# Running sums over the four columns of a batch: one scan with columns innermost in place of fades and additions column by column

## The chip, the cores and the metric

The kernel runs on one core of a Trainium2 chip. The metric is device time in microseconds (us), the median of several executions. One more execution was taken by the hardware profiler, and all rows below are from it. The engines are called as in the profile: PE (TensorE), DVE (VectorE), ACT (ScalarE), POOL (GpSimd), SP (SyncE). L1852 is line 1852 of the kernel before.

## What is computed

The input is x, 50000 nodes of 256 features, and a list of 62500 edges src, dst, sorted by dst. A graph attention layer with 8 heads of 32 features comes first, then a feed-forward layer over a chosen half of the nodes. The part that matters here is the attention over the edges that don't lead from a node to itself:

```python
q = (h @ Wq + bq).reshape(n, HEADS, HEAD_DIM) * scaling
k = (h @ Wk + bk).reshape(n, HEADS, HEAD_DIM)
v = (h @ Wv + bv).reshape(n, HEADS, HEAD_DIM)
s = jnp.einsum('ehd,ehd->eh', q[row], k[col])
m = jax.ops.segment_max(s, row, num_segments=n)
p = jnp.exp(s - m[row])
denom = jax.ops.segment_sum(p, row, num_segments=n)
attn = p / denom[row]
out = jax.ops.segment_sum(attn[:, :, None] * v[col], row, num_segments=n)
return out.reshape(n, HIDDEN) @ Wo + bo
```

## The kernel before

The program runs through four stages: it sorts the edges, makes a dense pass over all nodes (78 groups and a rest), then comes the edge stage, and at last the feed-forward layer over the chosen nodes. Engines run their own instruction lists, written out by hand; only semaphores order them against each other (wait_ge, then_inc). There is no planner and there are no pools: the order of an engine's list is the order of the code.

In the edge stage each of the 128 partitions holds a run of sorted edges. A batch is B = 4 columns, so 4 edges of every partition, and the stage is a loop over batches, two in each pass (u = 0, 1). For each batch POOL gathers the rows of the edges' two nodes (gather, L630) and later scatters the results (scatter, L647); ACT splits the rows into two halves of 16 bits (e_split, L878), DVE makes the low halves (e_rest, L1791), PE turns them (e_turn, L1140) and multiplies them by the weights (e_proj, L1159), and ACT evicts the products to pc (e_part, L891). DVE works through a batch in this order: e_soft (running maxima, L1811 to L1829), e_gain, e_sums (after ACT's exponential L909), e_values, e_rest for a batch further on, e_rows, e_scores for the next batch (L1799, L1804), e_stats, and L1943, which keeps the state of a partition's first run of edges.

The values of edges that lead to the same node are added as a running sum: state(k) = fade(k) * state(k-1) + weight(k) * value(k), with one fade a head. This is done in e_values, per batch, for columns k = 0 to 3, each of 256 floats that lie next to each other. wv holds the weighted values of the edges and, behind them, the node's own; L1865 makes both in one product of 512 elements. Then fade (L1849), add (L1852), divide (L1855, by the sum of the weights) and whole (L1860, adds the node's own value and tells e_v) run column by column, with dve.drain() wherever a result is read by the next instruction. between() stands for two rows of e_rows (L1887) that are placed between the products and the sums; they are the residual of the batch before. acc is the state, in two buffers u; ex5 holds exponentials, of which ex5[:, 2] are the fades; rec is one over the sum of weights.

Lines of other stages are named below for their access patterns. In the sorting passes L1393 scans 16 x 128 elements, L1438 adds as many that lie one after the other, and L1443 sums over the 16 digits, so that it reads elements that lie 128 floats apart. Behind the edge stage nrm and norm_s are tables of 395 rows with 4 floats each in every partition: L2040 reads nrm[:, :, 2] and writes a contiguous tile, L2044 copies a contiguous tile to norm_s[:, :, k], and L2046 multiplies a contiguous tile by nrm[:, :, 2] into norm_s[:, :, 0]. L1555 and L2170 have contiguous operands only.

Of the kernel before, what the change touches and what calls it, by code (L numbers as in the profile page):

```python
# [10 lines left out]
ACT = mybir.ActivationFunctionType  # L11
# [4 lines left out]
P = 128  # L16
D = 256
HEADS = 8
HD = D // HEADS
# [7 lines left out]
def gnn_ffn_kernel(nc, x, src, dst, Wq, bq, Wk, bk, Wv, bv, Wo, bo, wr, br, w1, b1, w2, b2, out):  # L27
# [34 lines left out]
    B = 4  # L62
# [12 lines left out]
    with ExitStack() as ctx:  # L75
        def sb(name, shape, dt=f32):
            return ctx.enter_context(nc.sbuf_tensor(name, shape, dt))

        def sem(name):
            return ctx.enter_context(nc.semaphore(name))  # L80
# [44 lines left out]
        def room(when):  # L125
            taken.setdefault(when, 0)

            def take(*shape, dt=f32, each=1):
                width = 1
                for n in shape[1:]:  # L130
                    width *= n
                a = taken[when]
                taken[when] += (width + each - 1) // each
                assert taken[when] <= SPACE, (when, taken[when])
                v = space[0:shape[0], a:taken[when]]
                if dt != f32:
                    v = v.bitcast(dt)[:, 0:width]
                names = "abcdef"[0:len(shape) - 1]
                if len(names) > 1:
                    sizes = {n: c for n, c in zip(names, shape[1:])}  # L140
                    v = v.rearrange(f"p ({' '.join(names)}) -> p {' '.join(names)}", **sizes)
                return v
            return take
# [86 lines left out]
        mid = room("mid")  # L230
# [8 lines left out]
        pc = mid(P, 2 * B, PW)  # L239
        prod = mid(P, B, 2 * D)  # L240
        raw = mid(P, 2, B, 2 * HEADS)
        no_self = mid(P, 2, B)
        both = mid(P, 2, HEADS, B)
        sm5 = mid(P, HEADS, B + 1)
        rst5 = mid(P, HEADS, B + 1)
        state = mid(P, 2, SW)
        acc = state[:, :, 0:B * D].rearrange("p u (k d) -> p u k d", k=B)
        dm5 = state[:, :, B * D:].rearrange("p u (s h k) -> p u s h k", s=2, h=HEADS)
        args = mid(P, 3, HEADS, B)
        past = mid(P, HEADS, B)  # L250
        ex5 = mid(P, 3, HEADS, B + 1)
        selfw = mid(P, HEADS, B)
        rec = mid(P, HEADS, B)
        wv = mid(P, B, 2 * D)
        faded = mid(P, 2, D)
        mean_v = mid(P, 2, D)
        outn = mid(P, B, D)
# [13 lines left out]
        head = mid(P, SW)  # L271
        fix = room("fix")
        fix(P, hc_at)
        facc = fix(P, D)
# [6 lines left out]
        tails = fix(P, D + HEADS)  # L281
# [3 lines left out]
        fex = fix(P, 4, HEADS)  # L285
# [11 lines left out]
        pick = sb("pick", [P, B])  # L297
# [57 lines left out]
        aside = sem("aside")  # L355
# [61 lines left out]
        e_ev = sem("e_ev")  # L417
        e_s1 = sem("e_s1")
        e_ex = sem("e_ex")
        e_v = sem("e_v")  # L420
        e_atp = sem("e_atp")
        e_att = sem("e_att")
# [325 lines left out]
        def _(act):  # L748
# [158 lines left out]
            def e_exp(b):  # L907
                act.wait_ge(e_s1, b + 1)
                act.activation(ex5[:, :, :, 1:B + 1], args[:, :, :, :], ACT.Exp, scale=SCALE).then_inc(e_ex, 1)  # L909

            def e_dev(b, v):
                act.wait_ge(e_var, b + 1)
                act.activation(sd_e[:, :], nr[:, v, :, 1], ACT.Sqrt, bias=eps[:, 0:1]).then_inc(e_sd, 1)
# [18 lines left out]
            with act.Fori(0, groups) as i:  # L932
                for u in range(2):
                    b = i * 2 + u
                    n = i * 8 + 4 * u
                    m = i * 4 + 2 * u
# [372 lines left out]
        def _(dve):  # L1309
# [472 lines left out]
            def heads(t):  # L1782
                return t.rearrange("p (h d) -> p h d", h=HEADS)

            def over_heads(t):
                return t.unsqueeze(2).to_broadcast([P, HEADS, HD])
# [8 lines left out]
            def e_scores(n, u, which):  # L1795
                for k in which:
                    dve.wait_ge(e_ev, (n + k) * 3 + 5)
                    s = 4 * u + k
                    dve.tensor_tensor(prod[:, k, :].rearrange("p (a d) -> p a d", a=2),  # L1799
                                      pc[:, s, 0:D].unsqueeze(1).to_broadcast([P, 2, D]),  # L1800
                                      pc[:, s, D:3 * D].rearrange("p (a d) -> p a d", a=2), ALU.mult)
                dve.drain()  # L1802
                for k in which:
                    dve.tensor_reduce(raw[:, u, k, :], prod[:, k, :].rearrange("p (a d) -> p a d", d=HD), AX, ALU.add)  # L1804
                dve.drain()
# [37 lines left out]
                dve.tensor_tensor(ex5[:, 1, :, 1:B + 1], selfw[:, :, :], rec[:, :, :], ALU.mult)  # L1843
                dve.drain()

            def e_values(n, m, u, between):
                def fade(k):
                    prev = acc[:, u, k - 1, :] if k else acc[:, 1 - u, B - 1, :]
                    dve.tensor_tensor(heads(faded[:, k % 2, :]), heads(prev), over_heads(ex5[:, 2, :, 1 + k]), ALU.mult)  # L1849

                def add(k):
                    dve.tensor_tensor(acc[:, u, k, :], faded[:, k % 2, :], wv[:, k, 0:D], ALU.add)  # L1852

                def divide(k):
                    dve.tensor_tensor(heads(mean_v[:, k % 2, :]), heads(acc[:, u, k, :]), over_heads(rec[:, :, k]),  # L1855
                                      ALU.mult)

                def whole(k):
                    dve.wait_ge(e_atp, m + (k // 2 + 1))
                    dve.tensor_tensor(outn[:, k, :], mean_v[:, k % 2, :], wv[:, k, D:2 * D], ALU.add)\  # L1860
                        .then_inc(e_v, 1)

                for k in range(B):
                    dve.wait_ge(e_ev, (n + k) * 3 + 6)
                    dve.tensor_tensor(wv[:, k, :].rearrange("p (s h d) -> p s h d", s=2, h=HEADS),  # L1865
                                      pc[:, 4 * u + k, 3 * D:5 * D].rearrange("p (s h d) -> p s h d", s=2, h=HEADS),
                                      ex5[:, 0:2, :, 1 + k].unsqueeze(3).to_broadcast([P, 2, HEADS, HD]), ALU.mult)
                dve.tensor_tensor(xr[:, u, :, D], pc[:, 4 * u:4 * u + B, 5 * D], cc[:, u, :, 2], ALU.mult)
                fade(0)
                between()  # L1870
                dve.drain()
                for k in range(B):
                    add(k)
                    if k:
                        whole(k - 1)
                    dve.drain()  # L1876
                    divide(k)
                    if k < B - 1:
                        fade(k + 1)
                    dve.drain()  # L1880
                whole(B - 1)

            def e_rows(v, n, which):

                for k in which:
                    dve.wait_ge(e_po, n + (k + 5))
                    dve.tensor_tensor(x1e[:, v, k, 0:D + 1], sort_ps[k % 2][:, 0:D + 1], xr[:, v, k, 0:D + 1],  # L1887
                                      ALU.add).then_inc(e_x1, 1)
# [33 lines left out]
            dve.memset(xr[:, 1, :, :], 0.0)  # L1922
            dve.memset(x1e[:, 0, :, :], 0.0)
            dve.memset(nr[:, :, :, :], 0.0)
            dve.drain()
            e_rest(0, 0)
            e_scores(0, 0, range(2))
# [2 lines left out]
            with dve.Fori(0, groups) as i:  # L1930
                for u in range(2):
                    b = i * 2 + u
                    n = i * 8 + 4 * u
                    e_soft(b, i, u)
                    e_gain(b, u)
                    e_sums(b, u)
                    e_values(n, i * 4 + 2 * u, u, lambda: e_rows(1 - u, n, range(2)))
                    e_rest(i * 2 + (u + 2), u)
                    e_rows(1 - u, n, range(2, B))
                    e_scores(n + 4, 1 - u, range(2))  # L1940
                    e_stats(i, 1 - u)

                    dve.scalar_tensor_tensor(head[:, :], state[:, u, :], is_head[:, ds(b + 1, 1)], head[:, :],  # L1943
                                             ALU.mult, ALU.add)
                    e_scores(n + 4, 1 - u, range(2, B))
# [23 lines left out]
            kept = prod[:, 1, 0:2 * HEADS * B].rearrange("p (s h k) -> p s h k", s=2, h=HEADS)  # L1969
            for s in range(2):  # L1970
                dve.tensor_tensor(kept[:, s], states[:, s], pick[:, :].unsqueeze(1).to_broadcast([P, HEADS, B]), ALU.mult)
            dve.tensor_scalar(facc[:, :], head[:, 0:D], pick[:, 0:1], None, ALU.mult)
            for k in range(1, B):
                dve.drain()
                dve.scalar_tensor_tensor(facc[:, :], head[:, k * D:(k + 1) * D], pick[:, k:k + 1], facc[:, :],
                                         ALU.mult, ALU.add)
            dve.drain()
            dve.tensor_reduce(fz[:, :], heads(prod[:, 0, 0:D]), AX, ALU.add)
# [13 lines left out]
            dve.tensor_scalar(fargs[:, 3, :], fargs[:, 3, :], 0.0, None, ALU.min)  # L1992
            dve.drain().then_inc(x_dve, 1)
            dve.wait_ge(x_act, 3)
            dve.tensor_tensor(heads(tails[:, 0:D]), heads(acc[:, 1, B - 1, :]), over_heads(fex[:, 0, :]), ALU.mult)
            dve.tensor_tensor(tails[:, D:], dm5[:, 1, 0, :, B], fex[:, 0, :], ALU.mult)
            dve.drain().then_inc(x_dve, 1)
            dve.tensor_tensor(heads(ftmp[:, 0:D]), heads(facc[:, :]), over_heads(fex[:, 2, :]), ALU.mult)
# [285 lines left out]
```

## Time and profile before

| what | value |
|---|---|
| median of 3 runs | 3068.36 us (3067.74 to 3070.86) |
| the profiled execution's own time | 3069.56 us |
| its span, first to last instruction | 3067.9 us |
| busy share of the span: PE, DVE, ACT, POOL | 80%, 73%, 58%, 54% |

The span is what the rows below are timed in. A busy share is a mean over stages that are bound by different engines; what the change is worth is read from the edge stage alone, from about 1080 to 1790 us.

### The profile page before, as it was taken

The page shows a single profiled execution, that of the slowest core. Times are in us where ns is not written, and L with a number is a line of the kernel's source. Part 1 is how long each engine was busy: PE and PEld are TensorE (multiplying, and loading weights), DVE is VectorE, ACT ScalarE, POOL GpSimd, SP SyncE. Part 2 cuts the span into 40 slices and gives each one's busy share as a digit, 9 for nine tenths or more (in the row PEclk, how much of TensorE's full clock was granted, in tenths as well). Part 3 has the DMA queues.
Part 4 walks back from the last instruction along what each step waited for, and adds up shares of the span by engine and source line. Part 5 has one row for each costly group of instructions (what it writes and reads, how often), then busy time and mean ns, then how long its engine had stood idle before and what let it go on. Part 6 is the DMA issues. An engine that isn't in the chain of part 4 may idle for free.

```text
span 3067.9 us, 55493 instructions
## 1 busy us (share of the span) xinstructions
PE 2459.8 (80%) x14688; PEld 1573.3 (51%) x14688; DVE 2237.9 (73%) x6768; ACT 1784.8 (58%) x3557; POOL 1656.0 (54%) x1865
## 2 busy tenths in 40 slices
PE   0475778687786599999999921299999999999997
PEld 0132556465565344544455411166676767676765
DVE  7898889899998679999999926555555555555553
ACT  0497668586786577777777710155555454545452
POOL 2577257374671257777777620255555555555552
PEclk9998999898998799999999955599999999999999
DMA  1101657476575412121112000011111111111111
GB/s 58 35 1 18 203 174 246 164 242 219 191 242 179 154 36 59 54 58 56 55 55 57 28 19 14 18 42 49 49 48 50 47 49 48 48 48 50 46 50 33
DMA packets 151026, 252.63 MB, mean 82 GB/s; under 512 B 55288, under 2 KB 108092, under 8 KB 150970
## 3 DMA queue, kind: packets, MB, share of 16 engines
q1 hardware_dynamic: 86776, 157.89, 15.0%
q0 software_dynamic: 59776, 90.68, 10.9%
q10 hardware_dynamic: 4418, 3.42, 0.4%
q8 instruction: 24, 0.39, 0.1%
q14 instruction: 32, 0.26, 0.0%
HBM read 113.03 MB, written 146.28 MB: 85 GB/s over the span
## 4 chain that ended last, share of the span: by engine, by line
PE 40%; DVE 24%; DVEq 11%; ACT 9%; issue 8%; POOL 4%; DMA 3%; POOLq 0%; ACTq 0%; SPq 0%
PE half L1258 25%; PE sort_ps L1258 8%; DVEq L1802 3%; PE sort_ps L1057 3%; ACT space L830 3%; ACT space L808 2%; POOL list L601 2%; DVE space L1799 2%; ACT space L816 1%; DVE space L1855 1%; PE tp_ps L1267 1%; DVEq L1876 1%; DVE space L1804 1%; DVE space L1887 1%; DMA list<-pay_blk,idx_blk 1%
## 5 line engine op out<-in xcount | busy, mean ns | idle before, releaser
L601 POOL DMA_INDIRECT list<-pay_blk,idx_blk x440 | 464.9, 1057 | 191.9 <-issue 99.2
L1258 PE MATMUL half<-w2s,space 128*128 128x256 f16 x4704 | 536.7, 273 | 0.0
L1086 PE MATMUL half<-wvoe,space 128*128 128x258 f32 x1564 | 433.1, 405 | 120.5 <-ACT space L816 75.6
L1258 PEld LDWEIGHTS half<-w2s,space 128*128 128x128 f16 x4704 | 460.3, 98 | 62.4
L1159 PE MATMUL half<-wqkv_s,space 128*128 128x512 f16 (+1 forms) x1956 | 424.2, 354 | 1.4 <-ACT space L969 1.1
L1086 PEld LDWEIGHTS half<-wvoe,space 128*128 128x128 f32 x1564 | 278.8, 198 | 200.2 <-DVE space L1615 135.8
L723 POOL DMA_INDIRECT out<-space x196 | 195.4, 997 | 272.4 <-DVE space L2229 227.7
L630 POOL DMA_INDIRECT space<-hx_t,space x224 | 258.2, 1153 | 126.1 <-issue 66.4
L997 ACT ACTIVATE space<-half,b1s 128x512 f16<-128x512 f32 x196 | 134.8, 688 | 295.7 <-PE half L1258 287.7
L1258 PE MATMUL half<-space,w1s 128*128 128x512 f16 x1176 | 273.6, 383 | 4.8 <-DVE space L2209 3.9
L1258 PE MATMUL sort_ps<-space,w1s 128*128 128x512 f16 x1176 | 269.9, 379 | 0.0
L989 ACT ACTIVATE space<-tp_ps 128x512 f16<-128x512 f32 x98 | 58.4, 597 | 353.0 <-PE tp_ps L1267 353.0
L1159 PEld LDWEIGHTS half<-wqkv_s,space 128*128 128x128 f16 x1956 | 175.7, 99 | 171.0 <-issue 41.5
L2226 DVE SCALAR_TENSOR_TENSOR space<-half,b2s 128x256 f32<-128x256 f32 x196 | 83.3, 425 | 240.7 <-PE half L1258 240.7
L715 POOL DMA_INDIRECT space<-out,space x196 | 199.7, 1019 | 86.9 <-issue 44.9
L715 POOL DMA_INDIRECT space<-norm_t,space x196 | 197.7, 1009 | 59.7 <-issue 59.7
L2218 DVE TENSOR_TENSOR space<-sort_ps,space 128x512 f16<-128x512 f32 x196 | 135.4, 691 | 117.1 <-ACT sort_ps L997 117.1
L891 ACT ACTIVATE space<-half 128x512 f32<-128x512 f32 x324 | 160.5, 527 | 91.2 <-PE half L1159 87.8
L2218 DVE TENSOR_TENSOR space<-half,space 128x512 f16<-128x512 f32 x196 | 135.5, 692 | 103.6 <-ACT half L997 103.5
L808 ACT ACTIVATE space<-space 128x256 f32<-128x256 f32 x391 | 200.6, 598 | 1.7 <-DVE space L1607 1.7
L830 ACT ACTIVATE space<-space 128x256 f32<-128x256 f32 x391 | 199.7, 586 | 2.6 <-DVE space L1635 2.6
L1258 PEld LDWEIGHTS sort_ps<-space,w1s 128*128 128x128 f16 x1176 | 115.2, 98 | 139.1 <-issue 0.6
(505 smaller groups left out, 4922.6 us busy)
## 6 DMA issues: line engine op xcount, KB each, us to landing
hx_t<-space SPq DMA_DIRECT2D x78, 650.0 KB, 3.3
space<-in_x SPq DMA_DIRECT2D x78, 640.0 KB
out<-space SPq DMA_DIRECT2D x78, 640.0 KB
list<-pay_blk,idx_blk POOLq DMA_INDIRECT x440
out<-space POOLq DMA_INDIRECT x308, 2.4
space<-hx_t,space POOLq DMA_INDIRECT x224
space<-out,space POOLq DMA_INDIRECT x196, 2.8
space<-norm_t,space POOLq DMA_INDIRECT x196, 2.4
```

Source lines behind the costliest of these rows:

```text
L601: pool.indirect_dma_start(lists[k % 2], IDX(ap=idx_blk[0:n, u, c:c + 1], axis=0), pay_blk[0:n, u, c:c + 1], None, bounds_check=list_end, o ...
L630: pool.indirect_dma_start(dest[:, u, k, :], None, hx_t, IDX(ap=gidx[:, u, s, k:k + 1], axis=0), bounds_check=table_end, oob_is_err=False)\
L715: pool.indirect_dma_start(dest, None, t, IDX(ap=fidx[:, b, c:c + 1], axis=0), bounds_check=table_end, oob_is_err=False)\
L723: pool.indirect_dma_start(out, IDX(ap=fidx[:, b, c:c + 1], axis=0), fo[:, b % 2, c, :], None, bounds_check=table_end, oob_is_err=False)\
L808: last_ = act.activation(hx[:, u, k, 0:D], xg[:, q, k, 0:D], ACT.Identity, bias=nmr[:, u, k:k + 1], scale=rs[:, u, k:k + 1])
L830: last_ = act.activation(ub[:, u, k, :], x1[:, u, k, 0:D], ACT.Identity, bias=shift[:, u, k:k + 1], scale=gain[:, u, k:k + 1])
L891: act.activation(pc[:, 4 * u + k, a:a + w], ps[:, 0:w], ACT.Copy, scale=1 / WS).then_inc(e_ev, 1)
L997: last_ = act.activation(dest, up_ps[k % 4], ACT.Gelu_apprx_tanh, bias=b1s[:, k:k + 1], scale=1 / WS)
L1086: pe.matmul(ps, ht[:, u, k, c * P:(c + 1) * P], wvoe[:, c, :], start=(c == 0), stop=False)
L1159: last_ = pe.matmul(ps, lhs(p, c), wqkv_s[:, q, c, a:b], start=(k == 0), stop=(k == len(steps) - 1))
L1258: last_ = pe.matmul(ps, lhs(a), rhs(b), start=(n == 0), stop=(n == len(steps) - 1))
L2218: dve.tensor_tensor(fh[:, u, 1, k, :], up_ps[k % 4], fh[:, u, 0, k, :], ALU.subtract)\
```

## The change

Columns become the innermost index of the state: acc is [256, 4] for each partition and buffer, no longer [4, 256], so that the four columns of one feature lie next to each other and the columns of one batch can be summed by one scan instruction that runs along k inside every feature. The scan needs a fade for each element; ACT spreads the fades of columns 1 to 3 over the 32 features of their heads (fades, a new tile, by an activation behind the exponential), and column 0 has the fade 0, set once, so that the scan starts afresh at every feature. The state of the batch before is faded by DVE as before and added into column 0 of wv ahead of the scan. One instruction then divides all four columns and turns them back to column by column (means, which lies in prod), and two of 512 elements add the node's own values (own, a tile of its own). DVE waits for e_v at the end of a batch ahead of e_scores, which overwrites prod.

```diff
-        acc = state[:, :, 0:B * D].rearrange("p u (k d) -> p u k d", k=B)
+        acc = state[:, :, 0:B * D].rearrange("p u (d k) -> p u d k", k=B)
...
-        wv = mid(P, B, 2 * D)
+        wv = mid(P, D, B)
+        own = mid(P, B, D)
+        fades = mid(P, D, B)
...
             def e_exp(b):
                 act.wait_ge(e_s1, b + 1)
                 act.activation(ex5[:, :, :, 1:B + 1], args[:, :, :, :], ACT.Exp, scale=SCALE).then_inc(e_ex, 1)
+                act.wait_ge(e_ex, b + 1)
+                act.activation(fades[:, :, 1:B].rearrange("p (h d) k -> p h d k", h=HEADS),
+                               ex5[:, 2, :, 2:B + 1].unsqueeze(2).to_broadcast([P, HEADS, HD, B - 1]), ACT.Copy)\
+                   .then_inc(e_fade, 1)
...
+            def e_values(b, n, m, u, between):
+                by_head = "p (h d) k -> p h d k"
+                whole = acc[:, u, :, :]
                 for k in range(B):
                     dve.wait_ge(e_ev, (n + k) * 3 + 6)
-                    dve.tensor_tensor(wv[:, k, :].rearrange("p (s h d) -> p s h d", s=2, h=HEADS),
-                                      pc[:, 4 * u + k, 3 * D:5 * D].rearrange("p (s h d) -> p s h d", s=2, h=HEADS),
-                                      ex5[:, 0:2, :, 1 + k].unsqueeze(3).to_broadcast([P, 2, HEADS, HD]), ALU.mult)
+                    s = 4 * u + k
+                    dve.tensor_tensor(heads(wv[:, :, k]), heads(pc[:, s, 3 * D:4 * D]), over_heads(ex5[:, 0, :, 1 + k]),
+                                      ALU.mult)
+                    dve.tensor_tensor(heads(own[:, k, :]), heads(pc[:, s, 4 * D:5 * D]), over_heads(ex5[:, 1, :, 1 + k]),
+                                      ALU.mult)
+                    if k == 0:
+
+                        dve.tensor_tensor(heads(faded[:, 0, :]), heads(acc[:, 1 - u, :, B - 1]),
+                                          over_heads(ex5[:, 2, :, 1]), ALU.mult)
                 dve.tensor_tensor(xr[:, u, :, D], pc[:, 4 * u:4 * u + B, 5 * D], cc[:, u, :, 2], ALU.mult)
-                fade(0)
                 between()
                 dve.drain()
-                for k in range(B):
-                    add(k)
-                    if k:
-                        whole(k - 1)
-                    dve.drain()
-                    divide(k)
-                    if k < B - 1:
-                        fade(k + 1)
-                    dve.drain()
-                whole(B - 1)
+                dve.tensor_tensor(wv[:, :, 0], wv[:, :, 0], faded[:, 0, :], ALU.add)
+                dve.drain()
+                dve.wait_ge(e_fade, b + 1)
+                dve.tensor_tensor_scan(whole.rearrange("p d k -> p (d k)"), fades[:, :, :].rearrange("p d k -> p (d k)"),
+                                       wv[:, :, :].rearrange("p d k -> p (d k)"), 0.0, ALU.mult, ALU.add)
+                dve.drain()
+                dve.tensor_tensor(means[:, :, :].rearrange("p k (h d) -> p h d k", h=HEADS),
+                                  whole.rearrange(by_head, h=HEADS),
+                                  rec[:, :, :].unsqueeze(2).to_broadcast([P, HEADS, HD, B]), ALU.mult)
+                dve.drain()
+                for p in range(2):
+                    dve.wait_ge(e_atp, m + (p + 1))
+                    dve.tensor_tensor(outn[:, 2 * p:2 * p + 2, :], means[:, 2 * p:2 * p + 2, :], own[:, 2 * p:2 * p + 2, :],
+                                      ALU.add).then_inc(e_v, 2)
...
+                    dve.wait_ge(e_v, b * 4 + 8)
+                    dve.sem_inc(aside, 1)
                     e_scores(n + 4, 1 - u, range(2))
...
+            head_k = head[:, 0:B * D].rearrange("p (d k) -> p d k", k=B)
+            dve.tensor_scalar(facc[:, :], head_k[:, :, 0], pick[:, 0:1], None, ALU.mult)
             for k in range(1, B):
                 dve.drain()
+                dve.scalar_tensor_tensor(facc[:, :], head_k[:, :, k], pick[:, k:k + 1], facc[:, :],
                                          ALU.mult, ALU.add)
```

How DVE's list of one batch changes is seen in the instructions that the two programs issue. All of these tiles lie in one large tensor, space, so the names in the rows say little and the lines and sizes count. Before, from the small product behind the four products of 512 elements, up to the second column's division:

```order
L1868 TENSOR_TENSOR space<-space 128x4
L1849 TENSOR_TENSOR space<-space 128x256
L1886 REGISTER_ALU
L1887 TENSOR_TENSOR space<-sort_ps,space 128x257 [waits e_po]
L1886 REGISTER_ALU
L1887 TENSOR_TENSOR space<-sort_ps,space 128x257 [waits e_po]
L1852 TENSOR_TENSOR space<-space 128x256
L1855 TENSOR_TENSOR space<-space 128x256
L1849 TENSOR_TENSOR space<-space 128x256
L1852 TENSOR_TENSOR space<-space 128x256
L1859 ISA
L1860 TENSOR_TENSOR space<-space 128x256 [waits e_atp]
```

The pieces for the last two columns repeat these. Now, at the same place, from the fourth column's two products (L1860 is now wv, L1862 own) to the first of the two sums:

```order
L1860 TENSOR_TENSOR space<-space 128x256 [waits e_ev]
L1862 TENSOR_TENSOR space<-space 128x256
L1868 TENSOR_TENSOR space<-space 128x4
L1889 REGISTER_ALU
L1890 TENSOR_TENSOR space<-sort_ps,space 128x257 [waits e_po]
L1889 REGISTER_ALU
L1890 TENSOR_TENSOR space<-sort_ps,space 128x257 [waits e_po]
L1871 TENSOR_TENSOR space<-space 128x256
L1874 SCALAR_TENSOR_TENSOR space<-space 128x1024 [waits e_fade]
L1877 TENSOR_TENSOR space<-space 128x256x4
L1882 ISA
L1883 TENSOR_TENSOR space<-space 128x512 [waits e_atp]
```

The two rows of e_rows (L1887, now L1890) keep their place between the products and the sums. Behind them the short instructions of 256 elements are replaced by an addition, the scan of 1024 elements (shown as SCALAR_TENSOR_TENSOR), the division of 256 x 4 and two sums of 512.

On ACT one activation comes in between the exponential (L913 now) and the evictions of the next batch (L895 now):

```order
L913 ACTIVATE space<-space 128x24x4 [waits e_s1]
L915 ACTIVATE space<-space 128x256x3 [waits e_ex]
L893 REGISTER_ALU
L894 ISA [waits e_v]
L895 ACTIVATE space<-half 128x512 [waits e_pj]
```

L915 is new; it waits for ACT's own exponential, and all that ACT had behind the exponential moves back by it.

## Rows read from the trace of the kernel before

**Rows 1.** The page: the span of the profiled execution.

```profile
span 3067.9 us, 55493 instructions
```

**Rows 2.** One line's instructions: min/median/max ns, first and last start.

```profile
L1868 DVE TENSOR_TENSOR space<-space x26: 157/159/198, 1102.2 to 1748.4; 128x4 f32<-128x4 f32 x26
```

**Rows 3.** Busy us of each engine, 1100 to 1760 us.

```profile
core 0: us, PE busy (x) PEld busy (x) DVE busy (x) ACT busy (x) POOL busy (x), PEclk, DMA share, GB/s
1100.00:1760.00 660.00, 626.10 (x3583) 329.36 (x3582) 601.89 (x1629) 495.95 (x842) 486.81 (x465) 0.98 0.19 52
```

**Rows 4.** Waits, 1100 to 1760 us: total us, times, longest us.

```profile
ACT space L909 <- DVE space L1829: 44.2, 25, 2.5
PEld tp_ps L1140 <- DVE space L1791: 41.1, 26, 2.3
...
POOL space L630 <- ACT space L900: 34.7, 20, 2.5
...
POOL out L647 <- ACT space L919: 17.3, 11, 2.5
...
DVE space L1811 <- issue: 6.4, 12, 0.6
```

**Rows 5.** DVE in order of time, one batch: start us, us.

```profile
1410.81 2.50 DVE L1865 TENSOR_TENSOR space<-space 128x512 f32<-128x512 f32 x4 [0.17 <-issue]
1413.23 0.16 DVE L1868 TENSOR_TENSOR space<-space 128x4 f32<-128x4 f32 x1
1413.30 0.42 DVE L1849 TENSOR_TENSOR space<-space 128x256 f32<-128x256 f32 x1
1413.64 0.75 DVE L1887 TENSOR_TENSOR space<-sort_ps,space 128x257 f32<-128x257 f32 x2
1414.48 0.42 DVE L1852 TENSOR_TENSOR space<-space 128x256 f32<-128x256 f32 x1
1414.98 0.43 DVE L1855 TENSOR_TENSOR space<-space 128x256 f32<-128x256 f32 x1
...
1420.92 2.35 DVE L1791 TENSOR_TENSOR space<-space 128x1024 f16<-128x1024 f32 x2
```

**Rows 6.** Two lines with scans (columns as in rows 2).

```profile
L1337 DVE TENSOR_TENSOR_SCAN space<-space,zeros x1: 1200/1200/1200, 23.7 to 23.7; 125x500 f32<-125x500 f32 x1
...
L1393 DVE TENSOR_TENSOR_SCAN space<-space x4: 4424/4425/4426, 73.6 to 755.5; - x4
```

**Rows 7.** Groups by line, 1100 to 1760 us: busy us, mean ns.

```profile
L1791 DVE TENSOR_TENSOR space<-space 128x1024 f16<-128x1024 f32 x52 | 61.2, 1218 | 1.2 <-ACT space L878 1.2
...
L891 ACT ACTIVATE space<-half 128x512 f32<-128x512 f32 x204 | 116.9, 597 | 80.2 <-PE half L1159 79.5
...
L878 ACT ACTIVATE space<-space 128x1024 f16<-128x1024 f32 x52 | 52.4, 1067 | 8.9 <-DMA space<-hx_t,space 8.9
```

**Rows 8.** Lines of other stages with and without strided operands (columns as in rows 2).

```profile
L1438 DVE TENSOR_TENSOR space<-space x4: 2293/2293/2294, 84.1 to 764.0; 128x2048 f32 x3, 125x2048 f32 x1
L1443 DVE TENSOR_REDUCE space<-space x4: 3577/3590/3609, 89.0 to 768.8; 128x128 f32<-128x2048 f32 x3, 125x128 f32<-125x2048 f32 x1
L1555 DVE TENSOR_SCALAR space<-cnt_n x1: 346/346/346, 280.5 to 280.5; 128x395 f32<-128x395 f32 x1
L2040 DVE TENSOR_SCALAR space<-space x1: 520/520/520, 1842.5 to 1842.5; 128x395 f32<-128x395 f32 x1
L2044 DVE COPY space<-space x2: 461/492/524, 1845.7 to 1846.0; 128x395 f32<-128x395 f32 x2
L2046 DVE TENSOR_TENSOR space<-space x1: 858/858/858, 1846.6 to 1846.6; 128x395 f32<-128x395 f32 x1
L2170 DVE TENSOR_TENSOR space<-space x9: 566/567/568, 1929.0 to 1947.7; 128x391 int32<-128x391 int32 x9
```

**Rows 9.** DVE and POOL in order of time, 1428 to 1433 us.

```profile
1428.39 1.33 DVE L1943 SCALAR_TENSOR_TENSOR space<-space,is_head 128x1104 f32<-128x1104 f32 x1
...
1428.98 2.83 POOL L630 DMA_INDIRECT space<-hx_t,space  x1 [0.31 <-issue]
...
1432.11 1.01 POOL L630 DMA_INDIRECT space<-hx_t,space  x1 [0.30 <-issue]
```

More of the change, by code:

```diff
@@ L243, in gnn_ffn_kernel @@
         both = mid(P, 2, HEADS, B)
+        means = prod[:, 0:2, :].rearrange("p a (b d) -> p (a b) d", b=2)
         sm5 = mid(P, HEADS, B + 1)
@@ L419, in gnn_ffn_kernel @@
         e_ex = sem("e_ex")
+        e_fade = sem("e_fade")
         e_v = sem("e_v")
@@ L1844, in e_sums @@
                 dve.drain()
[L1846 to L1861, printed above, removed]
+            def e_values(b, n, m, u, between):
+                by_head = "p (h d) k -> p h d k"
+                whole = acc[:, u, :, :]
@@ L1924, in _ @@
             dve.memset(nr[:, :, :, :], 0.0)
+            dve.memset(fades[:, :, 0], 0.0)
             dve.drain()
@@ L1936, in _ @@
                     e_sums(b, u)
-                    e_values(n, i * 4 + 2 * u, u, lambda: e_rows(1 - u, n, range(2)))
+                    e_values(b, n, i * 4 + 2 * u, u, lambda: e_rows(1 - u, n, range(2)))
                     e_rest(i * 2 + (u + 2), u)
                     e_rows(1 - u, n, range(2, B))
+                    dve.wait_ge(e_v, b * 4 + 8)
+                    dve.sem_inc(aside, 1)
                     e_scores(n + 4, 1 - u, range(2))
@@ L1971, in _ @@
                 dve.tensor_tensor(kept[:, s], states[:, s], pick[:, :].unsqueeze(1).to_broadcast([P, HEADS, B]), ALU.mult)
-            dve.tensor_scalar(facc[:, :], head[:, 0:D], pick[:, 0:1], None, ALU.mult)
+            head_k = head[:, 0:B * D].rearrange("p (d k) -> p d k", k=B)
+            dve.tensor_scalar(facc[:, :], head_k[:, :, 0], pick[:, 0:1], None, ALU.mult)
             for k in range(1, B):
                 dve.drain()
-                dve.scalar_tensor_tensor(facc[:, :], head[:, k * D:(k + 1) * D], pick[:, k:k + 1], facc[:, :],
+                dve.scalar_tensor_tensor(facc[:, :], head_k[:, :, k], pick[:, k:k + 1], facc[:, :],
                                          ALU.mult, ALU.add)
@@ L1994, in _ @@
             dve.wait_ge(x_act, 3)
-            dve.tensor_tensor(heads(tails[:, 0:D]), heads(acc[:, 1, B - 1, :]), over_heads(fex[:, 0, :]), ALU.mult)
+            dve.tensor_tensor(heads(tails[:, 0:D]), heads(acc[:, 1, :, B - 1]), over_heads(fex[:, 0, :]), ALU.mult)
             dve.tensor_tensor(tails[:, D:], dm5[:, 1, 0, :, B], fex[:, 0, :], ALU.mult)
```

## The prediction

> **What bounds the kernel now.** I read the page's span first [rows 1], then the stretch that the change touches. The edge stage runs 26 batches: line 1868 runs once in each, first at 1102.2 and last at 1748.4 us [rows 2], so a batch takes 646.2 / 25 = 25.85 us and the stage about 672 us, 22% of the span. The busy table of 1100 to 1760 us [rows 3] shows no engine far ahead: DVE 601.9 of 660 us, PE 626.1, ACT 496, POOL 487. Busy time alone doesn't name the bound, so the waits come next [rows 4]. The reader is to see which engine waits for whom: PE's weight loads of the turns (L1140) wait for DVE's low halves (L1791) in each of 26 batches, 41.1 us or 1.58 us a batch; ACT's exponential (L909) waits 44.2 us for DVE's L1829; POOL's gathers and scatters wait 34.7 and 17.3 us for ACT. DVE itself waits 6.4 us in all, at the loop's jump back. So DVE sets the pace, the others have 1.6 to 2 us of room a batch, and what DVE gains up to that room, or loses at all, is read off the span 26 times.
>
> The stretch that is rewritten is seen in one batch in order of time [rows 5]: from the first weighted product (L1865) at 1410.81 to the next step (L1791) at 1420.92, 10.11 us. Inside: four products of 512 elements take 2.42 us (0.605 each), the small product 0.07, a 256-element product with no drain behind it 0.34, two rows of e_rows with the drain 0.84, and a 256-element operation with a drain behind it 0.50 (L1852 starts at 1414.48, L1855 at 1414.98; 0.42 of work and 0.08 of gap).
>
> **The change, part by part, first as if every access were contiguous.** Removed per batch: all of these 10.11 us. Put in their place:
> - four wv products and four own products of 256 elements: 8 x 0.34 = 2.72
> - the one fade left: 0.34; the small product: 0.07; two rows and the drain, kept: 0.84
> - the addition of the faded state into column 0, with a drain: 0.50
> - the scan over 1024 elements. Two scans of before give its price [rows 6]: 500 elements 1200 ns, and the 16 x 128 = 2048 elements of the sorting pass 4425 ns, so 2.08 ns an element, and 1200 + 524 x 2.08 = 2.29 us, with the gap 2.37
> - the division of 1024 elements: L1791 has that length, 1218 ns [rows 7], with the gap 1.30
> - two sums of 512 elements: 2 x 0.605 = 1.21
>
> The sum is 9.35, a gain of 0.76 us a batch or 20 us in all. That is what the diff offers: behind the products, 16 short instructions and nine drains become six and four.
>
> **Strides.** With columns innermost, one column's elements lie four floats (16 bytes) apart. Each wv product now writes at that stride (4 x 256 elements), the fade reads at it (256), the addition into column 0 reads and writes at it (256), and the division writes 1024 elements whose innermost step is a whole column of 1 KB. The diff doesn't say that this costs anything; the rows of other stages do [rows 8]. A reduction that reads 2048 elements 512 bytes apart takes 3590 ns where a contiguous operation of 2048 takes 2293: 0.63 ns an element more. L2046 reads one operand and writes its result at exactly four floats: 858 ns for 395 elements against 567 for 391 contiguous ones, so (291 - 4) / 395 = 0.73 ns more. For writing alone there is only a copy, L2044, with a contiguous source: 461 and 524 ns, where a contiguous one-input operation of the same length takes 346 (L1555) and one that reads at the stride 520 (L2040). So a strided write added 115 to 178 ns where a strided read added 174, 0.66 to 1.0 of it. Bounds for the price of a strided write in these one-element-at-a-time products: 0.66 x 0.63 = 0.42 and 0.73 ns; zero only if the copy's excess has another reason. I take 0.60, near the strided rows and not near zero, since the copy is the only row that writes so without reading so. Then 2048 x 0.60 = 1.23, 256 x 0.63 = 0.16 for the fade and 256 x 0.73 = 0.19 for the addition: 1.58 us a batch. The Trainium skill, SBUF — State Buffer, section "Door 1: The DMA port swizzle", says that SBUF works in lines of 16 bytes, that each access that crosses to a new line pays, and gives four fp32 elements as how far one can stride for free. It names no price, and leaves open whether a stride of exactly four is still free; L2046 has that stride, and took 858 against 567 ns.
>
> **The rest.** ACT gets one more activation a batch: 768 elements, between 597 ns for 512 and 1067 for 1024 [rows 7], about 0.83 us, and it waits for the exponential just before it on its own engine, up to 0.3 us. Queued behind it are ACT's evictions of the next batch (L891), which PE waits for; about 1.1 us there is covered by PE's 1.58 us of waiting a batch [rows 4]. DVE wants the fades only behind 2.72 + 0.34 + 0.84 us of its own work, so its new wait costs nothing. The two rows of e_rows start 0.3 to 0.9 us later in the batch, and PE's output products with them; the same cover holds this, since L1791 moves by as much. The wait on e_v at the end of a batch asks for something that DVE itself did 3 us before; nothing. outn's increments come at the end in two steps of two instead of four, which PE and ACT use a batch later. At the end of the stage four 256-element operations read the saved state at the stride, 4 x 256 x 0.63 = 0.65 us once, on the path.
>
> **Sum.** -0.76 + 1.58 = +0.82 us a batch; 26 x 0.82 = 21.3, with the end 22 us. The profiled execution took 3069.56 us around its span of 3067.9 [rows 1], so 3091.6; the median of the runs shown is 1.2 lower, 3068.36, and the forecast for a median is 3090.4, slower by 0.7%. With the bounds of the write price: 0.42 gives 0.86 + 0.35 - 0.76 = +0.45, 12 us, 3081; 0.73 gives 1.50 + 0.35 - 0.76 = +1.09, 29 us, 3097; 0.1 us of unforeseen waits a batch would make it 3100.
>
> **Rivals.**
> *Strided writes are free* (a write buffer takes them). Then only the reads pay: -0.76 + 0.35 = -0.41 us a batch, -10.7 + 0.65, so 3058. For it: the price of a write alone stands on two executions of one copy; against it: those were 115 and 178 ns too long. It decides from a write price below 0.41 / 2048 = 0.20 ns an element, a third of what I take; prices between 0.1 and 0.3 would read as no change. Chance of faster 0.12, of no change 0.05.
> *POOL becomes the bound.* One gather instruction of POOL took 2.83 us instead of 1.01, beside DVE's L1943 and what follows it without a pause [rows 9]. The new scan (2.3 us), division and sums are long stretches too, where before there were short operations with gaps. POOL has 52 us of waits over 25.5 batches [rows 4], about 2 us, plus the 0.8 that DVE loses. If the scan and the division (2.3 + 1.9) both held POOL for their length, 1.4 us a batch would come out, 36 us on top: 3127. Against it: the four L1865, 2.4 us without a gap, are as long, and POOL's total waits leave room. Chance 0.06. The Trainium skill, SBUF — State Buffer, section "Who interferes with whom", says that a DVE instruction with two SBUF inputs blocks a GpSimd instruction that reads SBUF for its whole length; the row of 2.83 us fits it, and by that rule this rival is likelier than I make it.
> *ACT's new activation comes out of its cover*: its 1.1 us reach PE, then the evictions for L1799 on DVE, up to 26 x 1.1 = 29 us on top, 3119. It needs PE's 1.58 us gone first, which a slower DVE only enlarges. Chance 0.05.
> *Nothing moves* because another engine sets the pace: excluded by DVE's missing waits.
>
> **Numbers.** My forecast has 0.72, its own range 3081 to 3100. The chances: slower 0.72 + 0.06 + 0.05 = 0.83, no change 0.05, faster 0.12, with 0.2% (6 us) as what a measurement can tell from no change. The range leaves out the free writes and the upper end of the two others: 3066 to 3106.
>
> **What the new profile would show.** The wv products at about 0.57 us where own takes 0.42; the division at 1.8 to 2.0 us; the scan at 2.3; the batch at 26.7 us; PE's wait for the low halves unchanged or longer. A division at 1.2 us and wv at 0.42 would make me wrong, and so would POOL's instructions without pauses between batches.

## The result and the profile after

The changed kernel took 3095.39 us, the median of four runs (3093.11 to 3098.29); the kernel before took 3068.05 us beside it (3066.09 to 3070.86). The ratio is 1.0092, with an interval of 1.008 to 1.0104: 27.3 us slower. All views below have the columns of the groups ahead of the prediction. The profiled execution's span and the line that runs once a batch [rows 1, 2]:

```profile
span 3095.3 us, 55338 instructions
...
L1868 DVE TENSOR_TENSOR space<-space x26: 142/166/220, 1103.1 to 1775.8; 128x4 f32<-128x4 f32 x26
```

(1775.8 - 1103.1) / 25 = 26.91 us a batch, where it was 25.85. Times 26, the 1.06 us are 27.5 us: the edge stage holds the whole difference. Now the busy times of 1100 to 1760 us [rows 3] and the waits of the same stretch [rows 4]:

```profile
1100.00:1760.00 660.00, 604.71 (x3440) 316.33 (x3439) 610.86 (x1415) 497.71 (x835) 536.15 (x446) 0.98 0.19 51
...
PEld tp_ps L1148 <- DVE space L1799: 52.2, 25, 2.7
...
DVE space L1819 <- issue: 6.8, 14, 0.6
DVE space L1883 <- issue: 5.7, 25, 0.2
...
POOL space L634 <- ACT space L927: 0.3, 1, 0.3
```

PE waits longer for DVE's low halves, 2.1 us a batch in place of 1.6, and DVE still waits for hardly anything, as the engine that sets the pace would. The granted clock is 0.98 in both. One thing the prediction didn't forecast stands in POOL's numbers: 49 us more busy time, and its 52 us of waits for ACT [rows 4] have shrunk to 0.3. So two engines are now without waits, and which of them sets the pace takes an experiment (e5_pool).

DVE's groups by line in that stretch (busy us, mean ns), of the changed kernel:

```profile
L1860 DVE TENSOR_TENSOR space<-space 128x256 f32<-128x256 f32 x100 | 63.0, 630 | 4.0 <-ACT space L895 2.2
L1874 DVE TENSOR_TENSOR_SCAN space<-space 128x1024 f32<-128x1024 f32 x25 | 57.5, 2301 | 1.8
L1877 DVE TENSOR_TENSOR space<-space 128x1024 f32<-128x1024 f32 x25 | 48.6, 1945 | 1.9
L1862 DVE TENSOR_TENSOR space<-space 128x256 f32<-128x256 f32 x100 | 42.8, 428 | 0.0
L1883 DVE TENSOR_TENSOR space<-space 128x512 f32<-128x512 f32 x50 | 32.3, 688 | 5.7 <-issue 5.7
L1871 DVE TENSOR_TENSOR space<-space 128x256 f32<-128x256 f32 x25 | 15.8, 631 | 2.3
L1866 DVE TENSOR_TENSOR space<-space 128x256 f32<-128x256 f32 x25 | 15.2, 608 | 0.0
...
L1822 DVE COPY space<-space 128x8 f32<-128x8 f32 x24 | 6.4, 266 | 0.0
```

And one batch in order of time, as in [rows 5]:

```profile
1422.90 0.62 DVE L1860 TENSOR_TENSOR space<-space 128x256 f32<-128x256 f32 x1 [0.17 <-ACT space L895]
1423.36 0.41 DVE L1862 TENSOR_TENSOR space<-space 128x256 f32<-128x256 f32 x1
1423.69 0.59 DVE L1866 TENSOR_TENSOR space<-space 128x256 f32<-128x256 f32 x1
1424.22 0.60 DVE L1860 TENSOR_TENSOR space<-space 128x256 f32<-128x256 f32 x1
...
1427.52 0.62 DVE L1871 TENSOR_TENSOR space<-space 128x256 f32<-128x256 f32 x1
1428.21 2.29 DVE L1874 TENSOR_TENSOR_SCAN space<-space 128x1024 f32<-128x1024 f32 x1
1430.58 1.95 DVE L1877 TENSOR_TENSOR space<-space 128x1024 f32<-128x1024 f32 x1
1432.76 1.29 DVE L1883 TENSOR_TENSOR space<-space 128x512 f32<-128x512 f32 x2 [0.23 <-issue]
1433.97 2.35 DVE L1799 TENSOR_TENSOR space<-space 128x1024 f16<-128x1024 f32 x2
```

The rewritten stretch runs from 1422.90 to 1433.97, 11.07 us where it took 10.11. The price of the strides is read from the distances between starts, since the durations overlap. The next instruction starts 0.44 to 0.46 us after a strided wv product and 0.33 to 0.34 after a contiguous one: +0.12, four times. The fade holds DVE for 0.53 us (+0.19), the addition with its drain for 0.69 where one without strides took 0.50 in [rows 5] (+0.19), and the division takes 1945 ns where a contiguous operation of its length takes 1218 [rows 7].

### The profile page after: what moved, and what is told of

It is laid out like the page before. It is cut to its first block, busy times and chain, and to the rows that moved or that the text cites. A ratio compares the mean times of both kernels' runs of the same rounds, so it can differ in the third digit from the quotient of the medians.

```text
span 3095.3 us, 55338 instructions
## 1 busy us (share of the span) xinstructions
PE 2463.8 (80%) x14688; PEld 1573.8 (51%) x14688; DVE 2274.2 (73%) x6613; ACT 1805.9 (58%) x3583; POOL 1728.9 (56%) x1865
## 4 chain that ended last, share of the span: by engine, by line
PE 40%; DVE 26%; issue 9%; DVEq 9%; ACT 6%; POOL 6%; DMA 4%; POOLq 0%; ACTq 0%; SPq 0%
PE half L1266 25%; PE sort_ps L1266 8%; POOL list L605 4%; PE sort_ps L1065 3%; DVEq L1810 3%; DMA list<-pay_blk,idx_blk 2%; DVE space L1874 2%; ACT space L834 2%; DVE space L1877 2%; ACT space L812 2%; DVE space L1807 2%; PE tp_ps L1275 1%; DVE space L1860 1%; DVE space L1812 1%; DVE space L1890 1%
## 5 line engine op out<-in xcount | busy, mean ns | idle before, releaser
L895 ACT ACTIVATE space<-half 128x512 f32<-128x512 f32 x324 | 160.0, 527 | 90.4 <-PE half L1167 87.9
```

What stands on the lines that cost most here:

```text
L895: act.activation(pc[:, 4 * u + k, a:a + w], ps[:, 0:w], ACT.Copy, scale=1 / WS).then_inc(e_ev, 1)
```

## The experiments

Theory A is the prediction's: DVE sets the pace, the scan's form saves some, and the strided accesses of the new layout cost 1.58 us a batch. Its rival, B, is that POOL, held beside DVE's long instructions, sets the pace; C is that ACT's new activation comes out of its cover. In the expectations these are theories 1, 2 and 3.

**e1_contig** makes every strided access of the stretch contiguous, in shape and count otherwise the same; its sums then mix features and columns. The diffs of this section are shortened.

```diff
-                  dve.tensor_tensor(heads(wv[:, :, k]), ...
+                  flat = wv[:, :, :].rearrange("p d k -> p (d k)")
+                  dve.tensor_tensor(heads(flat[:, k * D:(k + 1) * D]), ...
-                      heads(acc[:, 1 - u, :, B - 1])
+                      heads(state[:, 1 - u, 0:D])
-              dve.tensor_tensor(wv[:, :, 0], wv[:, :, 0], faded[:, 0, :], ALU.add)
+              dve.tensor_tensor(flat[:, 0:D], flat[:, 0:D], faded[:, 0, :], ALU.add)
-              dve.tensor_tensor(means[:, :, :].rearrange("p k (h d) -> p h d k", h=HEADS),
+              dve.tensor_tensor(means[:, :, :].rearrange("p k e -> p (k e)").rearrange("p (h d k) -> p h d k", h=HEADS, k=B),
```

> The changed kernel with the same instructions and sizes, but every strided access of e_values made contiguous: the wv products, the faded state, the addition and the division read and write the same number of floats one after the other (so the sums mix features and columns). Theory 1, DVE sets the pace and the strides cost it: the new trace shows starts 0.12 us further apart at each of four wv products, 0.19 at the fade, 0.19 at the addition and 0.72 at the division, 1.58 us a batch, so 26 x 1.58 = 41 us less: 3054 us, below the kernel before. Theory 2, POOL now sets the pace, held by DVE's long instructions: only the division's length matters to it, 19 us less, 3077. Theory 3, ACT's new activation costs the time: no change, 3095.

Measured: 3070.59 us, median of ten runs that spread from 3054.79 to 3080.59; ratio 1.001 [0.9994, 1.0025]. The profiled run is the one of 3054.79. Two of its groups, from 1100 to 1750 us like all groups and waits of this section:

```profile
L1861 DVE TENSOR_TENSOR space<-space 128x256 f32<-128x256 f32 x103 | 43.3, 420 | 4.0 <-ACT space L895 2.1
L1878 DVE TENSOR_TENSOR space<-space 128x1024 f32<-128x1024 f32 x26 | 31.9, 1226 | 1.9
```

The products fell from 630 to 420 ns, the division from 1945 to 1226, the stretch to 9.50 us and the batch to 25.43. 11.08 - 9.50 = 1.58 us is the price that A gave to the strides. That run meets A's 3054 us. But the other runs are up to 26 us longer, and by its median this is a miss for A: something besides DVE came into play; e7_contig_pool takes that up.

**e2_div** makes only the division contiguous (the last pair of lines above).

> The changed kernel with only the division's result written contiguously (means then holds features and columns in another order). Theory 1: 26 x 0.72 = 19 us less, 3077 us. Theory 2: 19 us less too, 3077. Theory 3: no change, 3095.

Measured: 3078.76 us (3077.0 to 3078.99), ratio 1.0037 [1.0023, 1.0051], 16.6 us less than the changed kernel. The stretch takes 10.35 us, 0.73 less, and the division 1226 ns:

```profile
L1877 DVE TENSOR_TENSOR space<-space 128x1024 f32<-128x1024 f32 x25 | 30.6, 1226 | 1.9
```

26 x 0.73 = 19 us, so A's 3077 us holds within 2 us. B expected the same here, so this run doesn't tell the two apart.

**e3_wv** makes only the four wv products contiguous (the first pair).

> The changed kernel with only the four wv products written contiguously (wv then holds them in another order). Theory 1: 26 x 0.48 = 12 us less, 3083 us; if the whole difference of the durations counted (0.20 us each), 21 us less, 3074. Theory 2: no change, 3095. Theory 3: no change.

Measured: 3099.67 us (3090.76 to 3102.45), ratio 1.0098 [1.0077, 1.0119]: nothing gained, a miss for A. The products did fall to 421 ns, and in about half of the batches the stretch takes 10.6 us, as expected. In 10 of 26 it takes 11.8. The waits of this kernel and one such batch in order of time, DVE, ACT and POOL:

```profile
ACT space L882 <- DMA space<-hx_t,space: 67.9, 23, 6.0
...
DVE space L1799 <- ACT space L882: 14.1, 11, 3.0
```

```profile
1588.92 2.26 POOL L634 DMA_INDIRECT space<-hx_t,space  x1 [0.30 <-issue]
...
1591.84 2.29 DVE L1875 TENSOR_TENSOR_SCAN space<-space 128x1024 f32<-128x1024 f32 x1
1592.88 2.06 POOL L634 DMA_INDIRECT space<-hx_t,space  x1 [0.30 <-issue]
1594.20 1.95 DVE L1878 TENSOR_TENSOR space<-space 128x1024 f32<-128x1024 f32 x1
...
1596.73 2.00 ACT L882 ACTIVATE space<-space 128x1024 f16<-128x1024 f32 x2 [4.23 <-DMA space<-hx_t,space]
1598.77 2.36 DVE L1799 TENSOR_TENSOR space<-space 128x1024 f16<-128x1024 f32 x2 [1.07 <-ACT space L882]
```

The reader is to see a chain: POOL's gathers take 2.26 and 2.06 us in place of 1.01 [rows 9], the second one beside scan and division; the gathered rows land late, ACT's split (L882) waits 4.23 us for them, and DVE's L1799 waits 1.07 us for the split. POOL itself waits for hardly anything (0.6 us for ACT). The transfers themselves are not slower: the split starts 1.79 us after POOL's last gather ended (1592.88 + 2.06 to 1596.73), and 1.80 us in a batch of the kernel before in which ACT waited for the rows as well:

```profile
1412.69 1.50 POOL L630 DMA_INDIRECT space<-hx_t,space  x1 [0.30 <-ACT space L919]
...
1415.99 2.00 ACT L878 ACTIVATE space<-space 128x1024 f16<-128x1024 f32 x2 [0.87 <-DMA space<-hx_t,space]
```

So it is POOL that is late. With 0.48 us less of DVE's work, B's limit had been reached.

**e4_nofade** takes away ACT's activation and DVE's wait for it; the fades are set to zero once.

```diff
-                act.wait_ge(e_ex, b + 1)
-                act.activation(fades[:, :, 1:B]..., ACT.Copy).then_inc(e_fade, 1)
...
-                dve.wait_ge(e_fade, b + 1)
...
-            dve.memset(fades[:, :, 0], 0.0)
+            dve.memset(fades[:, :, :], 0.0)
```

> The changed kernel without ACT's activation that spreads the fades, and without DVE's wait for it (fades is set to 0 once, so the sums hold one edge each). Theory 1: no change, 3095 us within 3. Theory 2: no change. Theory 3: the 0.85 us of the activation a batch come back, 22 us less, 3073.

Measured: 3094.6 us (3093.12 to 3097.59), ratio 1.0092 [1.0075, 1.0109], the same as with it. C has fallen: the activation is covered.

**e5_pool**, **e6_wv_pool**, **e7_contig_pool** and **e8_before_pool** relieve POOL: the edge stage's scatter of norm_t is left out, 4 of its 16 DMAs a batch, in the changed kernel, in e3_wv, in e1_contig and in the kernel before. The waits on the scatters' semaphores ask for as much less.

```diff
-                    for t, s in ((out, ue[:, u, k, :]), (norm_t, nr[:, u, k, :])):
+                    for t, s in ((out, ue[:, u, k, :]),):
...
```

> The changed kernel with POOL relieved: the edge stage's scatter of norm_t is left out, four of the sixteen DMA instructions of a batch, so these nodes keep the statistics of the dense stage. Theory 1, DVE alone sets the pace of the changed kernel (26.9 us a batch) and POOL lies just beneath it: POOL waits again, the time stays at 3095 us within 4. Theory 2, POOL sets the pace: about 4 x 1.3 = 5.2 us of POOL's work a batch go, and the batch falls to what DVE needs alone.

> The kernel with only the wv products contiguous, which came out at 3099.7 us instead of the 3083 expected, again with the scatter of norm_t left out. If POOL had swallowed the gain there, as a second limit just beneath DVE's, the batch is now 26.9 - 0.48 = 26.4 us in every batch and the time 12 us under the changed kernel's, 3083. If the strided wv products cost nothing, it stays at 3095 or above.

> The kernel with all of e_values contiguous, whose runs lay between 3054.8 and 3080.6 us, again with the scatter of norm_t left out. If POOL's second limit made the spread, the runs now lie close together at 3054 us or a little below (26.9 - 1.58 = 25.3 us a batch). If it was something else, the spread stays.

> Control: the kernel before with the scatter of norm_t left out. DVE sets the pace there by both theories and POOL waited 2 us a batch, so no change: 3068 us within 4. What it loses or gains against 3068 is what the shortcut itself is worth and is to be taken off the three others.

Measured, medians with their ratios to the kernel before, 3068.57 us beside these four:

| kernel | us | ratio | batch, us | stretch, us |
|---|---|---|---|---|
| e5_pool | 3087.23 | 1.006 [1.0042, 1.0078] | 26.82 | 11.1 |
| e6_wv_pool | 3074.09 | 1.0023 [1.0013, 1.0033] | 26.31 | 10.59 |
| e7_contig_pool | 3048.63 | 0.9935 [0.9917, 0.9953] | 25.33 | 9.50 |
| e8_before_pool | 3060.67 | 0.9977 [0.9966, 0.9987] | 25.81 | |

The control, e8_before_pool, gains 7.9 us where at most about 4 were expected. Most of that lies behind the loop, as the line that runs once a batch shows for the control and then for e5_pool:

```profile
L1868 DVE TENSOR_TENSOR space<-space x26: 157/159/196, 1101.8 to 1747.0; 128x4 f32<-128x4 f32 x26
...
L1868 DVE TENSOR_TENSOR space<-space x26: 142/164/226, 1102.5 to 1773.0; 128x4 f32<-128x4 f32 x26
```

The control's last batch comes 1.4 us earlier than in the kernel before (1748.4 in [rows 2]), and its span is 7.2 us shorter (3060.7 against 3067.9). The changed kernel gains 8.2 us from the same edit, 0.3 more than the control, and its last batch comes 2.8 us earlier, so B is not what made it slow: by these traces the relief is worth 1.4 us more in its loop than in the control's. The 8.2 us are more than the 4 that A allowed for; the control explains them. But against e5_pool the contiguous products now give 13.1 us (e3_wv gave nothing), in every batch the stretch is 10.59 us; and all accesses contiguous give 38.6 us, with runs from 3045.25 to 3051.84 in place of e1_contig's 26 us of spread. POOL waits for ACT again, in e6_wv_pool and then in e7_contig_pool:

```profile
POOL space L634 <- ACT space L904: 132.7, 25, 6.0
```

```profile
POOL space L634 <- ACT space L904: 97.2, 25, 4.1
```

So POOL was the second limit, right below the first. The scatters that are left out are transfers too, but a slower transfer is not what held e3_wv, as its trace shows.

**e9_merged** and **e10_pairs** go back to the layout of before, where every access is contiguous, keep the fades and additions column by column, and take from the change only its fewer divisions and sums: one division of 1024 and two sums of 512 (e9_merged), or two of each of 512, placed between the fades and additions (e10_pairs, whose diff is shown; divide and whole there take a pair of columns).

```diff
...
                 for k in range(B):
-                    add(k)
+                    dve.tensor_tensor(acc[:, u, k, :], faded[:, k % 2, :], wv[:, k, 0:D], ALU.add)
-                    if k:
-                        whole(k - 1)
+                    if k == 2:
+                        whole(0)
                     dve.drain()
-                    divide(k)
                     if k < B - 1:
                         fade(k + 1)
+                        if k == 1:
+                            divide(0)
+                    else:
+                        divide(1)
                     dve.drain()
-                whole(B - 1)
+                whole(1)
...
```

> A version meant to beat both: the kernel before, columns outermost and every access contiguous, fades and additions column by column as before, but one division of 1024 elements and two sums of 512 for all four columns in place of four and four. By the rows of before the chain behind e_rows takes 7 x 0.50 + 1.30 + 2 x 0.605 = 6.01 us instead of 6.44: 0.43 us a batch, 11 us, 3057 us. If the longer division and sums hold POOL so that it becomes the bound, the gain stays out: 3068 or more, with DVE waiting for the rows that POOL gathers.

> As the version with one division, but two divisions and two sums of 512 elements, each pair of columns, put between the fades and additions so that no long stretch without a pause arises: 7 x 0.50 + 2 x 0.605 + 2 x 0.605 + 0.16 = 6.08 us, 0.36 us a batch, 9 us, 3059 us. If POOL is what limits the other version, this one is faster than it; if not, slower by 2 us.

Measured beside a kernel before of 3067.23 us: 3064.45 us, ratio 0.9989 [0.998, 0.9998], batch 25.66; and 3062.5 us, ratio 0.9982 [0.9972, 0.9991], batch 25.69. Both are faster than both kernels, but than the kernel before by 0.1 to 0.2% only: e9_merged by 2.8 us, a quarter of what was expected, and e10_pairs by 4.7 us, half of it. Whether POOL is what limits e9_merged, the two don't settle: e10_pairs came out 2 us faster, as expected for that case, but its batch is no shorter (25.69 against 25.66), and POOL still waited 25.4 us for ACT in e9_merged and 7.3 in e10_pairs. Part of the shortfall stands ahead of the last sum of e10_pairs, in DVE's order of time:

```profile
1417.29 0.69 DVE L1871 TENSOR_TENSOR space<-space 128x512 f32<-128x512 f32 x1 [0.21 <-issue]
```

The gap is 0.21 us, where other drains of [rows 5] cost 0.08. The instruction has a wait on a semaphore whose value is there already, directly behind a drain, as the first sum of the changed kernel does (0.23 us). The wait alone can't be the cause: the last sum of the kernel before (L1860) has the same wait behind a drain, and starts 0.08 us after the division's end:

```profile
1420.08 0.42 DVE L1855 TENSOR_TENSOR space<-space 128x256 f32<-128x256 f32 x1
1420.58 0.43 DVE L1860 TENSOR_TENSOR space<-space 128x256 f32<-128x256 f32 x1
```

What differs stands on the line of the wait in the changed kernel. The wait there is an instruction of its own, beside a register instruction that works out its value:

```profile
L1882 DVEq EVENT_SEMAPHORE  x52: 21/21/21, 1109.2 to 1782.0; - x52
L1882 DVEq ALU_OP  x39: 40/40/45, 1109.3 to 1781.9; - x39
```

In the kernel before, L1859 has register instructions only, 52 for 104 sums, and the trace has none ahead of the last sum. That these short instructions behind the drain make the gap is likely, but it was not tried by itself.

## Why the prediction was right, point by point

The forecast of 3090.4 us was 5 us below the measured 3095.39, inside its own range, and its mechanism held: DVE sets the pace, and the strides cost it more than the scan saves. Some terms were right by luck, and one of the prediction's own signs of being wrong did appear (POOL, below).

- **DVE sets the pace**: held. The strides of the changed kernel, the division of e2_div, and the gains of e6_wv_pool and e7_contig_pool over e5_pool came through in each of 26 batches. In e3_wv and in most runs of e1_contig, where POOL had no room left, the gain did not come through in full.
- **The stretch as if contiguous, 9.35 us**: mis-sized. e1_contig and e7_contig_pool measured 9.50. About 0.14 of the difference is the gap ahead of the first sum, 0.22 us a batch (5.7 / 25 at L1883) where I had priced 0.08. The scan was right: 2.29 us.
- **The strides, 1.58 us a batch**: right in the sum (4 x 0.12 + 0.19 + 0.19 + 0.72 = 1.58), and that by luck, since its parts were off and cancelled. A wv product lost 0.12 us, not 0.15, or 0.47 ns an element; its own duration grew by 0.20 (630 against 428 ns), but the next instruction starts before it ends. The division lost 0.72, not 0.61, or 0.70 ns an element. Fade and addition lost 0.19 us each where I had 0.16 and 0.19. The two writes lie within the bounds of 0.42 and 0.73 ns taken from [rows 8]; the fade's and the addition's 0.74 lie at the upper one. The Trainium skill, SBUF — State Buffer, "Door 1: The DMA port swizzle", says that each access that crosses to a new line of 16 bytes pays, and these did; it gives four fp32 elements as how far one can stride for free, and the stride of exactly four was not free here.
- **Nothing else moves on DVE**: mis-sized by 0.08 us a batch, 1.06 - 0.98. Nearly all of it is a copy of 8 elements, 266 ns at L1822 where L1814 of the kernel before took 193. The next instruction starts 0.24 or 0.46 us after it, and the longer time came in 3 of 26 batches before and comes in 12 of 26 now. Why is not known.
- **+0.82 us a batch**: 1.06 measured, 0.15 from the stretch and 0.08 from outside, 26 x 0.24 = 6 us. That is, within 1 us, the 5 us by which the forecast was low.
- **The four strided reads behind the stage, 0.65 us once**: right. One line's durations each, of the changed kernel:

```profile
L1980 DVE TENSOR_SCALAR space<-space,pick x1: 440/440/440, 1838.3 to 1838.3; 128x256 f32<-128x256 f32 x1
...
L1983 DVE SCALAR_TENSOR_TENSOR space<-space,pick x3: 662/665/667, 1838.9 to 1840.4; 128x256 f32<-128x256 f32 x3
```

  In the kernel before these took 346 and 484 ns: 94 + 3 x 181 = 637 ns.
- **Strided writes are free** (rival): fell, the division and the wv products show it, and undoing the division's stride alone gave back 16.6 us.
- **ACT comes out of its cover** (rival): fell, e4_nofade.
- **POOL becomes the bound** (rival): not in the changed kernel, since e5_pool gains what the control gains. The prediction named POOL's instructions without pauses as a sign that it is wrong, and that sign came, 0.3 us of waits; only e5_pool shows that the time did not hang on it. My argument against the rival, that POOL's waits leave room, was nearly used up, as these groups by line show, first of the kernel before, then of the changed one:

```profile
L630 POOL DMA_INDIRECT space<-hx_t,space x205 | 238.3, 1162 | 97.2 <-issue 61.2 <-ACT space L900 34.7 <-ACT space L919 1.2
L647 POOL DMA_INDIRECT out<-space x104 | 118.2, 1136 | 44.0 <-issue 26.5 <-ACT space L919 17.3 <-POOL space L639 0.2
L647 POOL DMA_INDIRECT norm_t<-space x104 | 108.4, 1042 | 31.7 <-issue 31.7
```

```profile
L634 POOL DMA_INDIRECT space<-hx_t,space x197 | 232.6, 1181 | 61.1 <-issue 60.8 <-ACT space L927 0.3
L651 POOL DMA_INDIRECT norm_t<-space x99 | 141.1, 1425 | 30.2 <-issue 30.2
L651 POOL DMA_INDIRECT out<-space x100 | 138.5, 1385 | 32.8 <-issue 32.7 <-POOL space L643 0.2
```

464.9 us over 413 instructions were 1.13 us each; 512.2 over 396 are now 1.29, so the 16 of a batch take 20.7 us in place of 18.0. POOL had 52 / 25.5 = 2.0 us of waiting a batch, and the slower batch gave 1.06 more; the longer instructions took 2.7 of these 3.1, and the gaps between them the rest. It had come to its limit without passing it. The rival was right that POOL would be held; the sum of it was 2.7 us a batch, not the 4.2 of scan and division together, and it was paid from POOL's own waits.

What stays open: e1_contig's longer runs left no profile. That its spread is gone in e7_contig_pool points to POOL, POOL waited only 2.9 us for ACT even in the fastest run, and e3_wv's trace shows how POOL would do it, but it is not shown for those runs.

## What to carry to other kernels

Before counting what a rewrite saves in instructions, price the access pattern that its layout forces on every neighbour, from a row of the same trace that has that stride: here ten instructions and five drains fewer behind the products, with four products more, were worth 0.6 us a batch (10.11 - 9.50), and the strides 1.6. A small part of the gain, 0.16 us a batch (25.85 - 25.69), could be had without strides (e10_pairs). And when one engine's instructions get longer, look at whether the next engine's waits have vanished, although the time shows nothing of it: there the next gain ends, as in e3_wv.

## What was unexpected of the hardware

POOL's gathers and scatters, mostly 1.0 us each, took 2.0 and 3.0 us when they started beside DVE's scan, and 1.7 beside its division. From POOL in order of time in the changed kernel (compare [rows 9]):

```profile
1402.27 2.03 POOL L651 DMA_INDIRECT out<-space  x1 [0.30 <-issue]
...
1410.47 0.98 POOL L651 DMA_INDIRECT out<-space  x1 [0.30 <-issue]
...
1414.61 3.27 POOL L634 DMA_INDIRECT space<-hx_t,space  x1 [0.51 <-issue]
...
1428.32 2.99 POOL L651 DMA_INDIRECT norm_t<-space  x1 [0.30 <-issue]
1431.61 1.67 POOL L651 DMA_INDIRECT out<-space  x1 [0.30 <-issue]
```

The longest, of 3.27 us, is no work of the change: it starts beside L1950 (1414.44, 1.33 us), which is L1943 of the kernel before, and has its like in [rows 9]. The one of 2.99 us starts 0.11 us behind the scan of 1428.21 and ends at 1431.31, in the middle of the division. It was held for about 2 of the 2.3 us of the scan. The Trainium skill, SBUF — State Buffer, "Who interferes with whom", says that a DVE instruction with two SBUF inputs blocks a GpSimd instruction that reads SBUF for its length; this row fits it, since POOL's scatter takes its row numbers from SBUF. Not every row does: the scatter of 1410.47 runs beside L1807 (1409.90, 1.30 us for two), which has two SBUF inputs too, and takes 0.98 us. Which of the instructions that stand beside it hold POOL, and for how long, no run here settles.

A strided write costs the instruction's own duration more (0.20 us for 256 elements) than it costs the next one's start (0.12, when that one is contiguous), and less for each element at a step of 16 bytes (0.47 ns) than in the division at a step of 1 KB (0.70 ns).
